# Graph neural network kernel: one gather from halves in six of eight pairs, one transposition behind three products, one copy ahead of a state

## Chip, cores and metric

One Trainium2 chip, one core. The metric is device time in microseconds (us): the median of three runs of the kernel before is 435.34 us (434.63 to 435.43). Lower is better.

## What is computed

There are 16 graphs of 512 nodes with 128 features and a 512 x 512 adjacency each. Two layers follow each other, each added to its input and normalised over the features:

```
x1 = layernorm(x + relu(d * (adj + I) * d @ x @ W.T + b))        d = rowsum(adj + I) ** -0.5
conv = relu(bn2(conv17(relu(bn1(conv1(x1))))) + x1)              17 taps along the nodes
s = x1 @ w_se.T + b_se;  A = exp(-|s_n - s_m| ** 2)              512 x 512 per graph
msg = relu(x1 @ w_msg.T + b_msg);  nmp = A @ msg                 the gather
r, z, n = gates of a GRU with input [conv, nmp] and state x1
out = layernorm(x1 + (1 - z) * n + z * x1)
```

In the kernel the mask `A` of the second layer is `exp(...)`, then multiplied by a tile that holds the adjacency (`mask`, line 1032; see below).

## The kernel before

The graphs are worked on in eight pairs (0 to 7), graph 0 and graph 1 of a pair; the features are mostly on the partitions and the 512 nodes on the free axis. Each engine has its own list of instructions, written out by hand in a function `body(pair, par, first, last)` and held together by semaphores. Nothing else sets the order. `par` alternates, and the tiles `x1T`, `x1h`, `x1l` exist twice, one set for each parity. While pair p goes through its second layer, pair p+1 goes through its first.

**Halves.** A product that shall be nearly as exact as float32 is written by `split3` (line 346) as three products of type float32r: high weight x high value, high weight x low value, low weight x high value. The high half is a copy that rounds (ScalarE), the low half is the whole less the high half (VectorE). The convolutions and all gates go that way: `x1h`/`x1l` for x1, `sig_h`/`sig_l` for the signals of the 17-tap convolution, `xch`/`xcl` for its result, `nmh`/`nml` for the gathered messages. The gather (`gather`, line 480, products on line 485), the product with the adjacency (`aggregate`, line 372, products on 377), its weights (line 383), and the transpositions stay whole float32. The trace counts each whole float32 product as two instructions.

**TensorE's list for a pair** (lines 564 to 609): five parts of the 17-tap convolution with the distance rows, the distances and the transpositions of the old pair between them; gather(0); aggregate(p+1) of graph 0 and 1; aggregate_through(0) (line 383); gather(1); aggregate_through(1); for graph 0 gate R (9 products), the hidden part of gate N (3), `transpose_x1(p+1, 0)` (line 405), gate Z (9), the input part of gate N (6); conv1 and messages of graph 0 of p+1; `transpose_x1(p+1, 1)`; gate R of graph 1; conv1 of graph 1, which waits for `x1l` of graph 1; messages; gate Z and N of graph 1.

**ScalarE's list**: the exponentials (line 769), the messages' relu in place (734), the row sums of the adjacency (`degree`, 664), `conv2_out` (`xch`, 776), the copies of the gathered and aggregated banks, `x1_norm` (line 643), tanh of the gates (788, 792), `x1_out` (copy `x1T`, line 683, and high half `x1h`, line 684, out of PSUM), `conv1_out` (692), `new_state` (tanh, 796), and the high halves of the signals (698).

**VectorE's list** between the masks and the first layer of the next pair: `second_norm` of the old pair, `scale_in(p+1, 0)` (line 918), `combine_mixed(0)` and `(1)` (lines 1067, 1069), `scale_in(p+1, 1)` (918, waits for GpSimd's `dinv`), `xc_lo` twice (1075), `nm_lo(0)` (1080), then for graph 0 of p+1 `first_layer_out` (927, waits for aggregate_through(0)), the sum (934), the statistics (901, 904, 907, 908), `nm_lo(1)`, the same for graph 1. Later come `x1_lo` (line 949, the low half of x1), the gates' products (1090, 1093), `far_signals`, `b2_lo` (968), and `state_out` (1103, 1106).

**GpSimd's list**: reciprocal square roots (1313) and a small product (1327) for the norms, `add_self_loops` (1321: adds the identity to the blocks on the diagonal of the adjacency; TensorE's aggregate waits for it), `degrees` (1313, gives `dinv`), `state_kept` (1360), `near_signals` (1344, 1345).

**SyncE's list**: all loads and stores. The load of the next adjacency waits for `em_ok`, the end of a mask.

Of the kernel before, what the change touches and what calls it, by code (L numbers as in the profile page):

```python
# [76 lines left out]
def gnn_kernel(nc, t, out):  # L77
    ctx = ExitStack()
    with ctx:
# [26 lines left out]
        def two(name, shape, dt=FP32):  # L106
# [28 lines left out]
            sb(name, [P, 2, len(ORDER), PW - 1], FP32R) for name in ("sig_h", "sig_l"))  # L135
        msg = sb("msg", [P, 2, NB, MSG + SE])
        rowsR = sb("rowsR", [P, 2, NB, NB * ROWS])
        rowsL = sb("rowsL", [P, 2, NB, ROWS])
        dL = sb("dL", [P, 2, P], FP32R)
        em_both = sb("em", [P, 2, NB, N])  # L140
        em = [em_both[:, s] for s in range(2)]
        gc = sb("gc", [P, PHASES, 2, PT])
        xch, xcl = two("xch", [P, N], FP32R), two("xcl", [P, N], FP32R)
# [35 lines left out]
        def bank(i):  # L179
# [29 lines left out]

        square_ok, rows_hi, rows_lo, rows_dup, rows_ok, rows_mm, dR_ok, dL_ok, dist_mm, exp_ok, em_ok, nm_mm, nmh_ok, nml_ok = (sem(x) for x in (  # L210
            "square_ok rows_hi rows_lo rows_dup rows_ok rows_mm dR_ok dL_ok dist_mm exp_ok em_ok nm_mm nmh_ok nml_ok").split())

# [132 lines left out]
        def _(pe):  # L345
# [134 lines left out]
            def gather(pair, s):  # L480
# [5 lines left out]
                mm.then_inc(nm_mm, 1)  # L486

            def cols(g):
                return slice(g * D, (g + 1) * D)

            def gate(pair, par, s, g, first, inside=None):

                if g == GATE_R and s == 0 and not first:
                    pe.wait_ge(out_ok, after(pair - 1, 0))
                if g == GATE_R:
                    pe.wait_ge(xch_ok, after(pair, s))
                    pe.wait_ge(xcl_ok, after(pair, s))
                    pe.wait_ge(nmh_ok, after(pair, s))
                    pe.wait_ge(nml_ok, after(pair, s))
                if s == 1:  # L500
                    pe.wait_ge((tr_ok, tz_ok)[g], after(pair, 0))
                split3(bank(g), whhh[:, cols(g)], whhl[:, cols(g)], (x1h[par][s], x1l[par][s]), True, False)
                split3(bank(g), wihh[:, 0, cols(g)], wihl[:, 0, cols(g)], (xch[s][:], xcl[s][:]), False, False)
                if inside is not None:
                    inside()
                split3(bank(g), wihh[:, 1, cols(g)], wihl[:, 1, cols(g)], (nmh[s][:], nml[s][:]), False, True).then_inc((r_mm, z_mm)[g], 1)
# [57 lines left out]
            def body(pair, par, first=False, last=False):  # L564
# [14 lines left out]
                if not last:  # L579
                    aggregate(pair + 1, 0)  # L580
                    aggregate(pair + 1, 1)
                    aggregate_through(pair + 1, 0)
                gather(pair, 1)
                if not last:
# [5 lines left out]
                gate_n_hidden(pair, par, 0, first)  # L590
                if not last:
                    transpose_x1(pair + 1, 0)
                gate(pair, par, 0, GATE_Z, first)
                gate_n_input(pair, 0)
# [44 lines left out]
        def _(act):  # L639
# [91 lines left out]

            def message_out(pair, s):
                act.wait_ge(mb_ok, of_pair(pair, 2 * s + 1, 4))
                nc.scalar.activation(msg[:, s, :, 0:D], msg[:, s, :, 0:D], ACT.Relu).then_inc(msg_ok, 1)

# [62 lines left out]
            def body(pair, par, first=False, last=False):  # L798
# [15 lines left out]
                exps(pair, 1, first)  # L814
                message_out(pair, 0)
                message_out(pair, 1)
                if not last:
                    degree(pair + 1, 1)
                if first:
                    act.wait_ge(staged_in, 16)  # L820
# [19 lines left out]
                if not last:  # L840
                    x1_norm(pair + 1, 1)
                    conv1_out(pair + 1, 0, False)
                new_state(pair, 0)
                if not last:
                    b2_hi(pair + 1, 0, False)
                    x1_out(pair + 1, 1 - par, 1, not first)
                gate_r_out(pair, 1, first)
# [46 lines left out]
        def _(dve):  # L894
# [137 lines left out]
            def mask(pair, s):  # L1032
# [3 lines left out]
                nc.vector.tensor_tensor(em[s], em[s], adjT[s][:], ALU.mult).then_inc(em_ok, 1)  # L1036

            def by_phase(v, half):
                return v.rearrange("p s (i r) -> p r s i", r=PHASES)[:, 2 * half:2 * half + 2]
# [114 lines left out]
            def body(pair, par, first=False, last=False):  # L1154
# [23 lines left out]
                if first:  # L1178
                    weights_lo(CONV2_WEIGHTS, GATE_WEIGHTS)
                combine_mixed(pair, 1)  # L1180
                if not last:
                    scale_in(pair + 1, 1)
                xc_lo(pair, 0)
# [16 lines left out]
                if not last:  # L1200
                    far_signals(pair + 1, 0)
                    b2_lo(pair + 1, 0)
                    x1_lo(pair + 1, 1 - par, 1)
                    message_out(pair + 1, 0, False)
                state_out(pair, 0)
                if not last:
# [102 lines left out]
        def _(pool):  # L1309
# [52 lines left out]
            def body(pair, par, first=False, last=False):  # L1362
                if not first:
                    state_kept(pair - 1, 1, 1 - par)
                if not last:
                    degrees(pair + 1, 0)
                if not first:
                    second_rsqrt(pair - 1, 0)
                    second_rsqrt(pair - 1, 1)
                if not last:  # L1370
                    add_self_loops(pair + 1, 0)
                    degrees(pair + 1, 1)
                    add_self_loops(pair + 1, 1)
                    first_rsqrt(pair + 1, 0)
# [55 lines left out]
```

## Time and profile before

| | |
|---|---|
| median of 3 runs | 435.34 us |
| the profiled execution | 435.29 us, span 433.5 us |
| busy share: TensorE, VectorE, ScalarE, GpSimd | 96%, 82%, 61%, 34% |
| share of TensorE in the chain that ended last | 86% |
| granted clock of TensorE | 0.998 of full speed |

Times below are us from the start of the span. In a timeline the columns are start, duration, engine, line, operation, output<-inputs, shape, and how many instructions the row merges; in brackets the idle time of the engine before it and what ended it. Durations of neighbours overlap a little, as an instruction starts before the one ahead has drained, so that the cost of one in a row of many is the distance between starts. Pair 3 begins its second layer at 186.8 and pair 4 at 236.84.

### The profile page before, as it was taken

Reading aid. Unit: us, or ns where it says so; the run is one execution under the profiler, and the core shown is the slowest. Engines: PE = TensorE matmul, PEld = TensorE weight load, DVE = VectorE, ACT = ScalarE, POOL = GpSimd, SP = SyncE. Lnnn points to the kernel's source line nnn. Section 1 sums busy time; section 2 is a strip of 40 time slices with the busy share of each in tenths; the row PEclk is TensorE's granted clock in tenths of the full one; section 3 lists DMA queues with packets and bytes.
Section 4 is the critical chain, followed back from the end, with each engine's and each line's share of the span. In section 5 each row is a group of like instructions: output and inputs, shape, how many; then the busy total and the mean of one; then the engine's idle time right before and its main releaser. Section 6 shows DMA issues by size and latency. Waiting matters only on the chain.

```text
span 433.5 us, 7032 instructions
## 1 busy us (share of the span) xinstructions
PE 418.1 (96%) x2333; PEld 323.4 (75%) x2333; DVE 353.3 (82%) x894; ACT 265.6 (61%) x538; POOL 145.3 (34%) x160
## 2 busy tenths in 40 slices
PE   7989989999999999999999999999999999999993
PEld 5858737897488956898478975899578984889673
DVE  2488977899679986899689987899878996799845
ACT  3278744765576845776556755768457746666434
POOL 1260142326142171424432271323523252421313
PEclk9999999999999999999999999999999999999999
DMA  8950544016330446107350255305361173000011
GB/s 298 355 174 2 192 124 147 25 57 235 103 119 25 151 141 192 52 1 240 105 166 24 98 194 135 110 2 192 119 183 41 14 273 87 17 2 2 2 50 48
DMA packets 42789, 48.71 MB, mean 112 GB/s; under 512 B 1664, under 2 KB 25856, under 8 KB 42624
## 3 DMA queue, kind: packets, MB, share of 16 engines
q1 hardware_dynamic: 42752, 48.25, 34.4%
q8 instruction: 19, 0.31, 0.3%
q14 instruction: 18, 0.15, 0.1%
HBM read 44.05 MB, written 4.19 MB: 111 GB/s over the span
## 4 chain that ended last, share of the span: by engine, by line
PE 86%; DVE 4%; DMA 3%; ACT 3%; POOL 1%; SPq 1%; issue 1%; DVEq 0%; ACTq 0%; POOLq 0%
PE ps L348 17%; PE ps L349 16%; PE ps L350 16%; PE ps L485 12%; PE ps L377 10%; PE ps L425 3%; PE ps L383 3%; DMA xT<-in_xT 2%; PE ps L561 2%; PE ps L405 2%; PE ps L478 1%; PE ps L435 1%; PE ps L367 1%; DMA adjT<-in_adjT 1%; DVE em L1036 1%; ACT w2h L669 1%
## 5 line engine op out<-in xcount | busy, mean ns | idle before, releaser
L1313 POOL TENSOR_TENSOR rstd<-rstd,neg_half 128x4 f32<-128x4 f32 x32 | 50.8, 1586 | 135.4 <-DVE rstd L907 133.4
L348 PE MATMUL ps<-sig_h,w2h 128*128 128x256 f32 x320 | 92.9, 290 | 0.8 <-issue 0.8
L349 PE MATMUL ps<-sig_l,w2h 128*128 128x256 f32 x320 | 90.8, 284 | 0.0
L350 PE MATMUL ps<-sig_h,w2l 128*128 128x256 f32 x320 | 90.7, 283 | 0.0
L348 PEld LDWEIGHTS ps<-sig_h,w2h 128*128 128x128 f32 x320 | 60.6, 189 | 4.3 <-issue 2.8
L349 PEld LDWEIGHTS ps<-sig_l,w2h 128*128 128x128 f32 x320 | 60.4, 189 | 0.3
L350 PEld LDWEIGHTS ps<-sig_h,w2l 128*128 128x128 f32 x320 | 60.4, 189 | 0.0
L485 PE MATMUL ps<-em,msg 128*128 128x512 f32 x128 | 57.4, 592 | 0.0
L377 PE MATMUL ps<-adjT,yd 128*128 128x512 f32 x112 | 49.6, 594 | 2.2 <-POOL adjT L1321 2.2
L1360 POOL TENSOR_TENSOR gate_tiles<-gate_tiles,x1T 128x512 f32<-128x512 f32 x16 | 23.8, 1490 | 61.8 <-DVE gate_tiles L1099 56.7
L377 PEld LDWEIGHTS ps<-adjT,yd 128*128 128x128 f32 x112 | 20.7, 189 | 30.0 <-issue 22.5
L769 ACT ACTIVATE em<-ps 128x2048 f32<-128x2048 f32 x16 | 30.0, 1875 | 17.7 <-PE ps L478 14.7
L485 PEld LDWEIGHTS ps<-em,msg 128*128 128x128 f32 x128 | 23.2, 190 | 23.5 <-issue 23.5
L776 ACT ACTIVATE xch<-gc 128x512 fp32r<-128x512 f32 x16 | 16.8, 1098 | 38.9 <-DVE gc L1069 38.9
L1036 DVE TENSOR_TENSOR em<-em,adjT 128x2048 f32<-128x2048 f32 x16 | 36.6, 2290 | 2.0 <-ACT em L769 2.0
L664 ACT ACTIVATE adjN<-adjN 128x513 f32<-128x513 f32 x60 | 36.9, 619 | 1.0 <-DMA adjN<-in_adjN 1.0
L1313 POOL TENSOR_TENSOR dinv<-deg,neg_half 128x4 f32<-128x4 f32 x16 | 20.0, 1249 | 46.0 <-ACT adjN L664 41.5
L643 ACT ACTIVATE xN<-xN,shift,rstd 128x128 f32<-128x128 f32 x62 | 25.6, 485 | 14.5 <-POOL shift L1327 14.5
L927 DVE SCALAR_TENSOR_TENSOR yd<-ps,dinv,b_rep 128x128 f32<-128x128 f32 x64 | 17.9, 342 | 19.0 <-PE ps L383 17.1
L643 ACT ACTIVATE mixed<-ps,shift,rstd 128x128 f32<-128x128 f32 x60 | 22.4, 466 | 1.1 <-POOL shift L1327 1.1
L348 PE MATMUL ps<-x1h,whhh 128*128 128x512 f32 (+1 forms) x49 | 21.7, 443 | 0.0
L1321 POOL TENSOR_TENSOR adjT<-adjT,first_weights 128x512 f32<-128x512 f32 x14 | 18.2, 1301 | 8.2 <-DMA adjT<-in_adjT 8.2
(168 smaller groups left out, 966.1 us busy)
## 6 DMA issues: line engine op xcount, KB each, us to landing
adjT<-in_adjT SPq DMA_DIRECT2D x15, 1024.0 KB, 5.5
adjN<-in_adjN SPq DMA_DIRECT2D x14, 1024.0 KB, 5.8
adjT<-in_adjT SPq DMA_DIRECT2D x18, 256.0 KB, 3.7
xN<-in_xN SPq DMA_DIRECT2D x16, 256.0 KB, 2.8
out<-mixed SPq DMA_DIRECT2D x15, 256.0 KB, 2.6
em<-in_w2T SPq DMA_DIRECT2D x1, 1088.0 KB, 10.5
adjN<-in_adjN SPq DMA_DIRECT2D x2, 512.0 KB, 3.9
gate_tiles<-in_staged SPq DMA_DIRECT2D x1, 576.0 KB, 10.1
```

What stands on the lines that cost most here:

```text
L348: nc.tensor.matmul(o, wh, parts[0], start=start, stop=False)
L349: nc.tensor.matmul(o, wh, parts[1], start=False, stop=False)
L350: return nc.tensor.matmul(o, wl, parts[0], start=False, stop=stop)
L377: mm = nc.tensor.matmul(bank(ADJ_BANK[s]), yd[s][:, mb, :], adjT[s][:, mb, :], start=mb == 0, stop=mb == NB - 1)
L485: mm = nc.tensor.matmul(bank(GATHER_BANK[s]), msg[:, s, b, 0:D], em[s][:, b, :], start=b == 0, stop=b == NB - 1)
L643: i = nc.scalar.activation(out_[:, b, :], src[:, b, :], ACT.Identity, bias=sh[:, b:b + 1], scale=rs[:, b:b + 1])
L664: i = nc.scalar.activation(adjN[:, b, :], adjN[:, b, :], ACT.Copy, accum_out=deg[s][:, b:b + 1])
L769: nc.scalar.activation(em[s].rearrange("p a b -> p (a b)"), ps[:, 4:8, :].rearrange("p a b -> p (a b)"), ACT.Exp, scale=2.0).then_inc(exp_ ...
L1036: nc.vector.tensor_tensor(em[s], em[s], adjT[s][:], ALU.mult).then_inc(em_ok, 1)
L1313: nc.gpsimd.tensor_tensor(out_, src, neg_half[:, 0:out_.shape[1]], ALU.pow).then_inc(done, 1)
L1321: nc.gpsimd.tensor_tensor(self_loops[s], self_loops[s], ident.unsqueeze(1).to_broadcast([P, NB, P]), ALU.add).then_inc(loops_ok, 1)
L1360: nc.gpsimd.tensor_tensor(kept[s], kept_factor[s], x1T[par][s], ALU.mult).then_inc(kept_ok, 1)
```

## The change

In pairs 1 to 6 (the second to the seventh) the gather of graph 1 is made of halves: 12 float32r products in place of 4 whole float32 ones. For this ScalarE writes the messages' relu into a new tile `msg_h` (the same instruction with another output) and copies the masked `em` of graph 1 into `em_h`, in two instructions of 128x1024; `em_h` is the pair of tiles `x1h` and `x1l` of the other parity, which nobody reads at that time. VectorE gets `message_lo` (one instruction, 128x512) and `mask_lo` (two of 128x1024, into the tile `sig_h`, after all parts of the convolution have read it). TensorE waits for both before the gather of graph 1.

Order: on VectorE `scale_in(p+1, 1)` moves ahead of `combine_mixed(1)`, behind which the new low halves stand, ahead of `xc_lo`. On GpSimd `degrees(p+1, 1)` and `add_self_loops(p+1, 0)` move between the two `second_rsqrt`, and `add_self_loops(p+1, 1)` behind the second of them. In pairs 0 to 6 `transpose_x1(p+1, 0)` moves from ahead of gate Z to behind the first three of its nine products; on ScalarE `x1_out(p+1, 1)` moves from behind `new_state(0)` and `b2_hi(0)` to ahead of them; on VectorE `b2_lo(p+1, 0)` moves from ahead of `x1_lo(p+1, 1)` to behind `message_out(p+1, 0)`.

```diff
+        msg_h, msg_l = (sb(name, [P, NB, D], FP32R) for name in ("msg_h", "msg_l"))
+        em_l = sig_h[:].rearrange("p s k i -> p (s k i)")[:, 0:NB * N].rearrange("p (b n) -> p b n", b=NB)
+        def em_h(par):
+            return x1h_pair[1 - par], x1l_pair[1 - par]
...
+            def gather_halves(pair, par):
+                pe.wait_ge(eml_ok, pair)
+                pe.wait_ge(msgl_ok, pair)
+                for b in range(NB):
+                    mm = split3(bank(GATHER_BANK[1]), msg_h[:, b, :], msg_l[:, b, :], (em_h(par)[b // 2][:, b % 2, :], em_l[:, b, :]),
+                                b == 0, b == NB - 1)
+                mm.then_inc(nm_mm, 1)
...
                 split3(bank(g), whhh[:, cols(g)], whhl[:, cols(g)], (x1h[par][s], x1l[par][s]), True, False)
+                if early is not None:
+                    early()
...
-                gather(pair, 1)
+                if first or last:
+                    gather(pair, 1)
+                else:
+                    gather_halves(pair, par)
...
-                if not last:
-                    transpose_x1(pair + 1, 0)
-                gate(pair, par, 0, GATE_Z, first)
+                gate(pair, par, 0, GATE_Z, first, None, None if last else lambda: transpose_x1(pair + 1, 0))
...
-                nc.scalar.activation(msg[:, s, :, 0:D], msg[:, s, :, 0:D], ACT.Relu).then_inc(msg_ok, 1)
+                nc.scalar.activation(msg_h[:] if halves else msg[:, s, :, 0:D], msg[:, s, :, 0:D], ACT.Relu).then_inc(msg_ok, 1)
+            def mask_hi(pair, par):
+                act.wait_ge(em_ok, after(pair, 1))
+                act.wait_ge(in_mm, after(pair - 1, 1))
+                for h in range(2):
+                    i = nc.scalar.activation(em_h(par)[h][:], em[1][:, 2 * h:2 * h + 2, :], ACT.Copy)
+                i.then_inc(emh_ok, 1)
...
                 if not last:
                     degree(pair + 1, 1)
+                if not first and not last:
+                    mask_hi(pair, par)
...
                     conv1_out(pair + 1, 0, False)
+                    x1_out(pair + 1, 1 - par, 1, not first)
                 new_state(pair, 0)
                 if not last:
                     b2_hi(pair + 1, 0, False)
-                    x1_out(pair + 1, 1 - par, 1, not first)
...
+            def mask_lo(pair, par):
+                dve.wait_ge(emh_ok, pair)
+                dve.wait_ge(c2_mm, of_pair(pair, 4, 5))
+                for h in range(2):
+                    i = nc.vector.tensor_tensor(em_l[:, 2 * h:2 * h + 2, :], em[1][:, 2 * h:2 * h + 2, :], em_h(par)[h][:].bitcast(FP32), ALU.subtract)
+                i.then_inc(eml_ok, 1)
+            def message_lo(pair):
+                dve.wait_ge(msg_ok, after(pair, 1))
+                nc.vector.scalar_tensor_tensor(msg_l[:], msg[:, 1, :, 0:D], 0.0, msg_h[:].bitcast(FP32), ALU.max, ALU.subtract).then_inc(msgl_ok, 1)
...
+                elif not last:
+                    scale_in(pair + 1, 1)
                 combine_mixed(pair, 1)
-                if not last:
-                    scale_in(pair + 1, 1)
+                if first:
+                    scale_in(1, 1)
+                elif not last:
+                    message_lo(pair)
+                    mask_lo(pair, par)
                 xc_lo(pair, 0)
...
                     far_signals(pair + 1, 0)
-                    b2_lo(pair + 1, 0)
                     x1_lo(pair + 1, 1 - par, 1)
                     message_out(pair + 1, 0, False)
+                    b2_lo(pair + 1, 0)
...
-                if not first:
+                if first:
+                    add_self_loops(1, 0)
+                    degrees(1, 1)
+                    add_self_loops(1, 1)
+                else:
                     second_rsqrt(pair - 1, 0)
+                    if not last:
+                        degrees(pair + 1, 1)
+                        add_self_loops(pair + 1, 0)
                     second_rsqrt(pair - 1, 1)
-                if not last:
-                    add_self_loops(pair + 1, 0)
-                    degrees(pair + 1, 1)
-                    add_self_loops(pair + 1, 1)
+                    if not last:
+                        add_self_loops(pair + 1, 1)
```

## Rows read from the trace of the kernel before

**Rows 1.** The page: busy time of TensorE, and the last chain by engine.

```profile
PE 418.1 (96%) x2333; PEld 323.4 (75%) x2333; DVE 353.3 (82%) x894; ACT 265.6 (61%) x538; POOL 145.3 (34%) x160
...
PE 86%; DVE 4%; DMA 3%; ACT 3%; POOL 1%; SPq 1%; issue 1%; DVEq 0%; ACTq 0%; POOLq 0%
```

**Rows 2.** By stretch: PE, PEld, DVE, ACT, POOL busy; clock, DMA share, GB/s.

```profile
186.80:236.84 50.04, 50.01 (x279) 38.53 (x278) 42.91 (x108) 32.33 (x66) 18.21 (x18) 1.00 0.37 116
```

**Rows 3.** Timeline of TensorE around the gather of graph 1, pair 3.

```profile
207.91 7.03 PE L377 MATMUL ps<-adjT,yd 128*128 128x512 f32 x16
214.78 1.05 PE L383 MATMUL ps<-first_weights,xT 128*128 128x128 f32 x8
215.67 3.60 PE L485 MATMUL ps<-em,msg 128*128 128x512 f32 x8
219.10 1.05 PE L383 MATMUL ps<-first_weights,xT 128*128 128x128 f32 x8
219.91 0.48 PE L348 MATMUL ps<-x1h,whhh 128*128 128x512 f32 x1
220.23 0.40 PE L349 MATMUL ps<-x1l,whhh 128*128 128x512 f32 x1
```

**Rows 4.** Timeline of TensorE: both transpositions of x1, and conv1 of graph 1.

```profile
222.79 0.60 PE L405 MATMUL ps<-first_weights,xN 128*128 128x128 f32 x4
...
228.29 0.60 PE L405 MATMUL ps<-first_weights,xN 128*128 128x128 f32 x4
...
230.58 0.40 PE L350 MATMUL ps<-nmh,wihl 128*128 128x512 f32 x1
231.00 0.47 PE L348 MATMUL ps<-x1h,w1h 128*128 128x512 f32 x1
```

**Rows 5.** Timeline of ScalarE, 208 to 229.

```profile
208.31 2.09 ACT L776 ACTIVATE xch<-gc 128x512 fp32r<-128x512 f32 x2 [4.94 <-DVE gc L1069]
...
220.84 1.65 ACT L643 ACTIVATE xN<-xN,shift,rstd 128x128 f32<-128x128 f32 x4 [0.94 <-POOL shift L1327]
...
223.43 0.60 ACT L683 ACTIVATE x1T<-ps 128x512 f32<-128x512 f32 x1 [0.37 <-PE ps L405]
223.92 0.59 ACT L684 ACTIVATE x1h<-ps 128x512 fp32r<-128x512 f32 x1
...
228.30 0.71 ACT L796 ACTIVATE gate_tiles<-gate_tiles,columns 128x512 f32<-128x512 f32 x1
```

**Rows 6.** Timeline of VectorE, 207 to 231.

```profile
207.14 1.13 DVE L1069 TENSOR_TENSOR gc<-gc,gate_tiles 128x512 f32<-128x512 f32 x1
209.19 1.76 DVE L918 TENSOR_TENSOR yd<-xN,dinv 128x512 f32<-128x512 f32 x1 [0.91 <-POOL dinv L1313]
210.87 2.00 DVE L1075 SCALAR_TENSOR_TENSOR xcl<-gc,xch 128x512 fp32r<-128x512 f32 x2
212.79 0.68 DVE L1080 TENSOR_TENSOR nml<-ps,nmh 128x512 fp32r<-128x512 f32 x1
215.95 1.12 DVE L927 SCALAR_TENSOR_TENSOR yd<-ps,dinv,b_rep 128x128 f32<-128x128 f32 x4 [2.48 <-PE ps L383]
...
230.21 0.69 DVE L949 TENSOR_TENSOR x1l<-x1T,x1h 128x512 fp32r<-128x512 f32 x1 [0.34 <-ACT x1h L684]
```

**Rows 7.** Timeline of GpSimd, 206 to 211.

```profile
206.46 1.27 POOL L1321 TENSOR_TENSOR adjT<-adjT,first_weights 128x512 f32<-128x512 f32 x1
...
209.13 1.27 POOL L1321 TENSOR_TENSOR adjT<-adjT,first_weights 128x512 f32<-128x512 f32 x1
```

**Rows 8.** By source line: durations in ns, min/median/max.

```profile
L1036 DVE TENSOR_TENSOR em<-em,adjT x16: 2282/2290/2304, 45.0 to 400.6; 128x2048 f32<-128x2048 f32 x16
...
L968 DVE TENSOR_TENSOR sig_l<-hP,sig_h x16: 279/284/509, 31.5 to 385.1; 128x132 fp32r<-128x132 f32 x16
L968 DVE TENSOR_TENSOR sig_l<-mixed,sig_h x16: 696/700/709, 43.8 to 392.0; 128x528 fp32r<-128x528 f32 x16
...
L918 DVE TENSOR_TENSOR yd<-xN,dinv x14: 680/685/1769, 48.4 to 359.3; 128x512 f32<-128x512 f32 x14
```

More of the change, by code:

```diff
@@ L208, in gnn_kernel @@
             "b2h_ok nearh_ok farh_ok mixedh_ok b2l_ok nearl_ok farl_ok mixedl_ok").split())
-        square_ok, rows_hi, rows_lo, rows_dup, rows_ok, rows_mm, dR_ok, dL_ok, dist_mm, exp_ok, em_ok, nm_mm, nmh_ok, nml_ok = (sem(x) for x in (
-            "square_ok rows_hi rows_lo rows_dup rows_ok rows_mm dR_ok dL_ok dist_mm exp_ok em_ok nm_mm nmh_ok nml_ok").split())
+        square_ok, rows_hi, rows_lo, rows_dup, rows_ok, rows_mm, dR_ok, dL_ok, dist_mm, exp_ok, em_ok, emh_ok, eml_ok, msgl_ok, nm_mm, nmh_ok, nml_ok = (sem(x) for x in (
+            "square_ok rows_hi rows_lo rows_dup rows_ok rows_mm dR_ok dL_ok dist_mm exp_ok em_ok emh_ok eml_ok msgl_ok nm_mm nmh_ok nml_ok").split())
         c2_mm, b2_out_ok, gc_step, xch_ok, xcl_ok = (sem(x) for x in "c2_mm b2_out_ok gc_step xch_ok xcl_ok".split())
@@ L486, in gather, with gate @@
                 mm.then_inc(nm_mm, 1)
+            def gather_halves(pair, par):
[5 more added lines that the diff above has]
+                mm.then_inc(nm_mm, 1)
             def cols(g):
                 return slice(g * D, (g + 1) * D)
-            def gate(pair, par, s, g, first, inside=None):
+            def gate(pair, par, s, g, first, inside=None, early=None):
                 if g == GATE_R and s == 0 and not first:
@@ L730, in rows_out, with message_out @@
                 nc.scalar.activation(dR[1][:], bank(5), ACT.Copy).then_inc(dR_ok, 1)
-            def message_out(pair, s):
+            def message_out(pair, s, halves):
                 act.wait_ge(mb_ok, of_pair(pair, 2 * s + 1, 4))
-                nc.scalar.activation(msg[:, s, :, 0:D], msg[:, s, :, 0:D], ACT.Relu).then_inc(msg_ok, 1)
+                nc.scalar.activation(msg_h[:] if halves else msg[:, s, :, 0:D], msg[:, s, :, 0:D], ACT.Relu).then_inc(msg_ok, 1)
[5 more added lines that the diff above has]
+                i.then_inc(emh_ok, 1)
             def state_factor_end():
@@ L814, in body @@
                 exps(pair, 1, first)
-                message_out(pair, 0)
-                message_out(pair, 1)
+                message_out(pair, 0, False)
+                message_out(pair, 1, not first and not last)
                 if not last:
                     degree(pair + 1, 1)
+                if not first and not last:
+                    mask_hi(pair, par)
                 if first:
```

## The prediction

> **What bounds the kernel now.** I read the page first: TensorE is busy for 96% of the span and makes 86% of the chain that ended last [rows 1]. Busy shares hide where an engine waits, so next came the busy time by stretches cut at the pairs: pair 3 takes 50.04 us, of which TensorE is busy 50.01, VectorE 42.91, ScalarE 32.33, at the full clock, 1.00 [rows 2]. The five other pairs with the same work look the same. So in a pair every product taken off TensorE shortens the kernel, as long as the next engine keeps up; VectorE with 7.1 us to spare is the one to watch. The timelines then show the single places. The gather of graph 1 is four whole float32 products, eight instructions [rows 3]. One small gap is left: the last product of gate R of graph 1 starts at 230.58, the next at 231.00 [rows 4], 0.42 us where such products follow each other every 0.23. It ends 0.10 after `x1l` of graph 1 is done, 230.21 + 0.69 = 230.90 [rows 6]. So conv1 waits there some 0.19 us for VectorE, once in each of pairs 0 to 6 (seven such gaps, 0.18 to 0.20).
>
> **The gather on TensorE.** From the start of aggregate_through(0) to that of aggregate_through(1) it is 219.10 - 214.78 = 4.32 us [rows 3]. In the new order the products of the gather are the same kind that gates use. From 220.23 to 222.79 there lie 11 starts [rows 3, 4]: 0.233 us each. The first one after whole float32 products takes 0.32 (219.91 to 220.23), and it starts 0.81 after the aggregate_through ahead (219.10 to 219.91) [rows 3]. New distance: 0.81 + 0.32 + 11 x 0.233 = 3.69 us. Gain 0.63 us a pair, in six pairs 3.8. Behind float32r products a whole float32 one starts without loss, as the transposition at 222.79 does. Bounds of this term: 0.60 and 0.67.
>
> **The transposition behind three products** adds nothing to TensorE: it stands among float32r products before and after. It pays only by its hour. `x1_norm` ends at 220.84 + 1.65 = 222.49 and TensorE asks for it at 222.79 [rows 4, 5], 0.30 later. That end hangs on aggregate_through(0), which is ahead of the gather and doesn't come earlier in relation to it, while TensorE would come 0.63 earlier: without the move it would stand some 0.35 us. With it, it comes at 222.79 - 0.63 + 3 x 0.233 = 222.86, with 0.36 in hand. `x1l` of graph 0 is late by 0.07 then, and conv1 of graph 0 still has twelve products between: 2.52 us for nine (below) and 0.70 for three more, against 2.55 for `x1l`. That costs nothing.
>
> **The copy ahead of the new state.** Transposition to `x1l`, from the chain of graph 0 that waits for nothing else: 0.64 until `x1T` starts, 0.49 to the start of `x1h`, 0.59 for it [rows 4, 5], 0.04 and 0.69 on VectorE [rows 6], 0.10 to TensorE: 2.55 us. TensorE's own way from the transposition at 228.29 over nine products is 2.52 (to 230.58 + 0.23) [rows 4]. So 0.03 of the 0.19 is left, a gain of 0.16 in seven pairs, 1.1 us. Without the reorder the gap would grow by the 0.63 that TensorE gains, as ScalarE has `new_state` (0.71) ahead of that copy [rows 5]. What is late instead: `new_state` of graph 0 by about 0.5 us beside its old hour; `state_out`, which reads it, stands behind `x1_lo` and the messages on VectorE, and is covered by them. The high half `b2_hi` goes with it, and its low half `b2_lo` was moved behind them too: 0.28 us at most [rows 8] that now stands in VectorE's full stretch. Bounds of the term: 0 and 1.3 for seven pairs.
>
> **What VectorE gets.** `message_lo` is like `x1_lo`, 0.69 [rows 6]. A `mask_lo` of 1024 elements lies between the 528 (0.70) and the 2048 ones (2.29) [rows 8]: 0.70 + 496/1520 x 1.59 = 1.22. Each overlaps the next by 0.08, as 209.19 + 1.76 against 210.87 shows [rows 6]: 0.61 + 1.14 + 1.14 = 2.9 us a pair. Their due time on TensorE is the gather of graph 1, at 215.1 to 215.7, and they are through at about 212.5 to 213.5: no wait there. But `xc_lo`, `nm_lo(0)` and the first layer of the next pair are queued behind them. The stretch has free: 0.91 ahead of 209.19, which goes away because `dinv` comes earlier and `scale_in` stands ahead of a combination, and 2.48 ahead of 215.95 [rows 6]. 3.39 - 2.9 leaves 0.5.
>
> **Collisions with GpSimd.** `scale_in` takes 1.76 at 209.19 where its median is 0.685 [rows 6, 8], and `add_self_loops` began at 209.13 [rows 7]: 1.08 lost. The 1.13 of line 1069 at 207.14 lies beside the other `add_self_loops` (206.46 to 207.73) [rows 6, 7], where one of its size takes 0.69 (line 949) [rows 6]: 0.44 lost. In the new order both of GpSimd's adds lie beside VectorE instructions with two inputs in SBUF. I count two full losses, 2.16 in place of 1.52, which leaves 0.5 - 0.64 = -0.14. VectorE also reaches this stretch later in relation to TensorE: TensorE is 0.79 earlier a pair, VectorE 0.79 less the 0.28 of `b2_lo`, so 0.25 to 0.28 less. Together about 0.4 us late at `first_layer_out(0)`, against the 0.36 in hand at the transposition less some 0.06 for the signal. I take 0.1 us a pair lost, 0.6 in all; the ends are 0 (the two adds miss the two-input instructions as now) and 1.2 a pair (one more full loss).
>
> **What costs nothing.** ScalarE's two copies of `em`: at most twice the 0.59 of a 512 copy each, 2.4 us, into the 4.94 that it idles ahead of 208.31 [rows 5]. The relu keeps its instruction. GpSimd does the same work; the second `second_rsqrt` comes some 2 us later, and its reader, the output norm of graph 1, stands behind the output norm of graph 0 and the copy of aggregate(1), whose products end at 214.8 [rows 3]. SyncE's list and what its loads wait for (`em_ok`) are unchanged. The tail is pair 7, unchanged.
>
> **A rule beside the rows.** The blocked `scale_in` shows that one engine's instruction waits for the other's. The Trainium skill (SBUF — State Buffer, Who interferes with whom) says that a VectorE instruction with two SBUF inputs and a GpSimd one that reads SBUF exclude each other, for the whole length of whichever started first; by that rule, the trace agrees (1.08 of an add of 1.27). It speaks against this change, as `message_lo` and `mask_lo` have two SBUF inputs each and the add of graph 1 lands beside them; how much is the slower rival below.
>
> **Sum.** 3.8 + 1.1 - 0.6 = 4.3 us. The profiled execution took 435.29, which gives 431.0; the median of the runs is 435.34, 0.05 above it, and gives 431.0 too. A pair goes from 50.04 to about 49.35.
>
> **Rivals.**
> (a) *Part of the gain is lost in small waits*, for `x1N` of graph 0, or for the add of self loops of graph 0: that one ended at 207.73 [rows 7], and aggregate(0) starts at 207.91 [rows 3]; `degrees` is now ahead of it, a root of the norm behind it. For it: both margins are under 0.4 us. Against: VectorE's later work has idle spots where it catches up. Waits of 0.3 to 0.6 a pair: 4.9 - 6 x 0.45 = 2.2 us of gain, 433.1. Chance 0.18.
> (b) *VectorE takes over and the gain is gone*: 0.7 to 1.0 us a pair lost at the transposition: 434.5 to 436.1. It needs half a collision more than I count. Chance 0.08.
> (c) *Slower*: a third full collision. The add of graph 1 waits for its 1 MB load, or gets through only between the pieces of `mask_lo`, so VectorE loses another 1.08 behind 210. Then `first_layer_out(0)` is 1.5 late, TensorE stands 1.2 at the transposition against a gain of 0.79: +0.4 in six pairs, less 0.16 in pair 0, 437.5. It turns from gain to loss where VectorE is over 1.1 us late at line 927. Against: the load is there by about the time that GpSimd reaches it now as before. This is what the page's rule would make of an unlucky order. Chance 0.08.
> (d) *The products don't run faster than whole ones*: 435.5 or so. The gates' rows speak against it. Chance 0.01.
> Forecast, 430.2 to 432.2: 0.65.
>
> **How the numbers follow.** A measurement of this kernel tells about 0.2% (0.87 us) from no change. Faster by more: the forecast, (a), and a small part of (b), 0.84. Within: most of (b) and (d), 0.08. Slower: (c) and the edge of (b), 0.08. The range reaches from both small terms at their best (4.0 + 1.3 - 0.1 = 5.2 us, 430.1) up over most of (a), 433.3; what is left out is the rest of (a), (b), (c) and (d), under 0.2.
>
> **What would show it.** Right: the gather of graph 1 as 12 products in some 2.8 us, aggregate_through(1) 3.69 after aggregate_through(0); pairs of 49.2 to 49.5 us with TensorE busy throughout; the gap ahead of conv1 of graph 1 down to 0.23 to 0.26 between starts; VectorE's idle time ahead of line 927 down from 2.48 to nearly none; ScalarE's idle time ahead of line 776 shorter by 2 us. Wrong: TensorE waiting on line 405 for `x1_norm` or on line 377 for GpSimd, or on the first product of the gather for `em_l`; VectorE's two-input instructions at 1.7 us and more in more than two places a pair.

## The result, and the profile after

The changed kernel takes 430.73 us (median of 4 runs, 429.96 to 431.55) where the kernel before takes 434.99 (4 runs): ratio 0.9896, 95% interval 0.9875 to 0.9916. The profiled execution took 430.90 with a span of 429.1 us, 4.4 less than the 433.5 before. The page of the changed kernel, to hold against [rows 1]:

```profile
PE 413.9 (96%) x2357; PEld 328.3 (77%) x2357; DVE 368.7 (86%) x912; ACT 276.3 (64%) x550; POOL 144.3 (34%) x160
```

VectorE works 15.4 us more, TensorE 4.2 less. The busy time of each engine over two pairs (pair 3 from its dist_rows on, and the next), against [rows 2]; columns as there:

```profile
187.21:236.50 49.29, 49.29 (x285) 39.35 (x284) 45.43 (x111) 34.19 (x69) 17.80 (x18) 1.00 0.38 118
236.50:285.77 49.27, 49.27 (x284) 39.35 (x283) 45.41 (x111) 34.14 (x69) 17.82 (x18) 1.00 0.37 118
```

A pair is 0.77 us shorter and TensorE is busy for all of it. Between the starts of the distance rows in pair 1 and in pair 7 there are six whole pairs: 88.50 to 388.80 before, 88.67 to 384.28 after, 50.05 and 49.27 us each. That length is read to some 0.01 us in one execution, where the median of a few runs moves by half a microsecond. So the experiments below are judged by it first.

TensorE around the gather of graph 1, against [rows 3]:

```profile
213.39 1.05 PE L390 MATMUL ps<-first_weights,xT 128*128 128x128 f32 x8
214.20 0.48 PE L355 MATMUL ps<-x1h,msg_h 128*128 128x512 f32 x1
...
216.87 0.40 PE L357 MATMUL ps<-x1l,msg_l 128*128 128x512 f32 x1
217.10 1.05 PE L390 MATMUL ps<-first_weights,xT 128*128 128x128 f32 x8
...
221.47 0.60 PE L412 MATMUL ps<-first_weights,xN 128*128 128x128 f32 x4
...
226.28 0.60 PE L412 MATMUL ps<-first_weights,xN 128*128 128x128 f32 x4
...
228.56 0.39 PE L357 MATMUL ps<-nmh,wihl 128*128 128x512 f32 x1
228.82 0.47 PE L355 MATMUL ps<-x1h,w1h 128*128 128x512 f32 x1
```

The two aggregate_through are 3.71 us apart in place of 4.32: the gather saves 0.61. The gap ahead of conv1 of graph 1 is 0.26 between starts in place of 0.42 [rows 4]: 0.16 to 0.17 saved. Together they are the 0.78 of a pair, so nothing else on TensorE's way through it got longer or shorter. VectorE in the same stretch, against [rows 6]:

```profile
203.81 0.74 DVE L1107 SCALAR_TENSOR_TENSOR gc<-ps,bn_fac,gc 128x512 f32<-128x512 f32 x1
204.59 1.17 DVE L1109 TENSOR_TENSOR gc<-gc,gate_tiles 128x512 f32<-128x512 f32 x1
205.68 0.68 DVE L947 TENSOR_TENSOR yd<-xN,dinv 128x512 f32<-128x512 f32 x1
...
207.06 1.69 DVE L1109 TENSOR_TENSOR gc<-gc,gate_tiles 128x512 f32<-128x512 f32 x1
208.67 0.68 DVE L1076 SCALAR_TENSOR_TENSOR msg_l<-msg,msg_h 128x512 fp32r<-128x512 f32 x1
209.27 1.22 DVE L1071 TENSOR_TENSOR sig_h<-em,x1h 128x1024 fp32r<-128x1024 f32 x1
210.41 1.22 DVE L1071 TENSOR_TENSOR sig_h<-em,x1l 128x1024 fp32r<-128x1024 f32 x1
...
214.56 1.12 DVE L956 SCALAR_TENSOR_TENSOR yd<-ps,dinv,b_rep 128x128 f32<-128x128 f32 x4 [0.41 <-PE ps L390]
```

The new instructions cost what was read off for them (0.68, 1.22, 1.22). The wait for `dinv` (0.91) is gone. Two instructions are stretched by GpSimd's adds, 1.17 and 1.69 where 0.69 is their own time, and 0.41 us of idle time is left ahead of line 956. The adds, against [rows 7]:

```profile
203.94 1.27 POOL L1366 TENSOR_TENSOR adjT<-adjT,first_weights 128x512 f32<-128x512 f32 x1
...
206.93 1.27 POOL L1366 TENSOR_TENSOR adjT<-adjT,first_weights 128x512 f32<-128x512 f32 x1
```

And ScalarE: `x1_norm` ends at 219.46 + 1.65 = 221.11, 0.36 ahead of the transposition at 221.47, and the copy of graph 1 starts 0.63 after its transposition.

```profile
208.78 2.14 ACT L803 ACTIVATE xch<-gc 128x512 fp32r<-128x512 f32 x2 [4.90 <-DVE gc L1109]
...
219.46 1.65 ACT L662 ACTIVATE xN<-xN,shift,rstd 128x128 f32<-128x128 f32 x4 [1.56 <-POOL shift L1372]
...
226.91 0.60 ACT L702 ACTIVATE x1T<-ps 128x512 f32<-128x512 f32 x1 [0.52 <-PE ps L412]
```

One sign that the prediction named did not come. ScalarE's idle time ahead of `xch` (line 776 before, 803 now) was to be 2 us shorter; it is 4.90 in place of 4.94 [rows 5]. The two copies of `em` do take 2.0 us of ScalarE ahead of it, but `xch` waits for VectorE's combination, which now stands behind `scale_in(p+1, 1)`: in relation to TensorE's gather(0) it starts 1.85 later than before. Nothing that TensorE needs is late by it.

**The account of the 4.4 us.** Six pairs give 4.69, pair 0 gives 0.21 (52.68 to 52.47). The opening took 0.38 more in this execution (dist_rows of pair 0 at 36.20, 35.82 before) and the tail 0.12 more. The opening holds loads, and among the twelve further profiles below, all with the same opening, it lies anywhere from 35.06 to 37.68, so those 0.38 are scatter and no cost of the change.

### The profile page after: what moved, and what is told of

Read it like the earlier page. It is cut to its first block, busy times and chain, and to the rows that moved or that the text cites. A ratio compares the mean times of both kernels' runs of the same rounds, so it can differ in the third digit from the quotient of the medians.

```text
span 429.1 us, 7122 instructions
## 1 busy us (share of the span) xinstructions
PE 413.9 (96%) x2357; PEld 328.3 (77%) x2357; DVE 368.7 (86%) x912; ACT 276.3 (64%) x550; POOL 144.3 (34%) x160
## 4 chain that ended last, share of the span: by engine, by line
PE 85%; DMA 6%; DVE 3%; ACT 3%; POOL 1%; SPq 1%; issue 1%; ACTq 0%; POOLq 0%; DVEq 0%
PE ps L355 18%; PE ps L356 18%; PE ps L357 18%; PE ps L384 10%; PE ps L492 7%; PE ps L432 3%; PE ps L390 3%; DMA em<-in_w2T 3%; DMA mixed<-in_adjN 2%; PE ps L579 2%; PE ps L412 2%; PE ps L485 1%; PE ps L442 1%; DMA adjT<-in_adjT 1%; ACT w2h L688 1%; DVE em L1065 1%
## 5 line engine op out<-in xcount | busy, mean ns | idle before, releaser
L1358 POOL TENSOR_TENSOR rstd<-rstd,neg_half 128x4 f32<-128x4 f32 x32 | 48.8, 1526 | 132.9 <-DVE rstd L936 131.0
L492 PE MATMUL ps<-em,msg 128*128 128x512 f32 x80 | 35.8, 592 | 0.0
L1358 POOL TENSOR_TENSOR dinv<-deg,neg_half 128x4 f32<-128x4 f32 x16 | 17.2, 1077 | 45.9 <-ACT adjN L683 41.5
L492 PEld LDWEIGHTS ps<-em,msg 128*128 128x128 f32 x80 | 14.5, 189 | 14.9 <-issue 14.9
L1366 POOL TENSOR_TENSOR adjT<-adjT,first_weights 128x512 f32<-128x512 f32 x14 | 20.0, 1426 | 9.3 <-DMA adjT<-in_adjT 9.2
L978 DVE TENSOR_TENSOR x1l<-x1T,x1h 128x512 fp32r<-128x512 f32 x16 | 11.6, 728 | 11.4 <-ACT x1h L703 11.4
```

The lines of the kernel that those rows point to most:

```text
L492: mm = nc.tensor.matmul(bank(GATHER_BANK[s]), msg[:, s, b, 0:D], em[s][:, b, :], start=b == 0, stop=b == NB - 1)
L1358: nc.gpsimd.tensor_tensor(out_, src, neg_half[:, 0:out_.shape[1]], ALU.pow).then_inc(done, 1)
L1366: nc.gpsimd.tensor_tensor(self_loops[s], self_loops[s], ident.unsqueeze(1).to_broadcast([P, NB, P]), ALU.add).then_inc(loops_ok, 1)
```

## The experiments

Each kernel is the changed one with the edit shown. "Pair" is the mean length of pairs 1 to 6 in its trace. Medians are of 4 to 12 runs; ratios are to the kernel before on the same chip, with 95% intervals. The rows come from several chips, so between two of them the ratio and the pair say more than the medians.

| kernel | us | ratio (interval) | pair |
|---|---|---|---|
| before, after | 434.99, 430.73 | 0.9896 (0.9875 to 0.9916) | 50.05, 49.27 |
| transposition back | 432.64 | 0.9950 (0.9928 to 0.9972) | 49.70 |
| copy back | 431.59 | 0.9916 (0.9891 to 0.9941) | 49.43 |
| moves alone | 434.50 | 0.9979 (0.9960 to 0.9998) | 49.88 |
| halves alone | 434.14 | 0.9969 (0.9954 to 0.9985) | 49.87 |
| one more piece | 434.11 | 0.9958 (0.9941 to 0.9975) | 49.83 |
| two more pieces | 441.03 | 1.0130 (1.0102 to 1.0158) | 51.10 |
| small pieces | 430.16 | 0.9873 (0.9854 to 0.9893) | 49.27 |
| old order | 431.89 | 0.9903 (0.9885 to 0.9921) | 49.48 |
| pair 0 too | 431.06 | 0.9928 (0.9909 to 0.9947) | 49.27 |
| the change again | 430.55 | 0.9908 (0.9893 to 0.9922) | 49.40 |
| pair 0 behind weights | 429.97 | 0.9885 (0.9861 to 0.9909) | 49.27 |
| the change, third time | 429.85 | 0.9877 (0.9853 to 0.9901) | 49.27 |

**1. Transposition back.**

```diff
-                gate(pair, par, 0, GATE_Z, first, None, None if last else lambda: transpose_x1(pair + 1, 0))
+                if not last:
+                    transpose_x1(pair + 1, 0)
+                gate(pair, par, 0, GATE_Z, first)
```

> The changed kernel with transpose_x1(p+1, 0) back ahead of gate Z. In the changed kernel the transposition starts at 221.47 and x1_norm ends at 221.11; without the three products TensorE asks at 220.77. Theory: TensorE waits some 0.35 to 0.40 us there in pairs 1 to 6 and not in pair 0; pairs of 49.6 to 49.7 us in place of 49.27, 2.1 to 2.4 us slower than the changed kernel, 432.8 to 433.2. Rival: the wait is swallowed by the gap ahead of conv1 of graph 1 or by nothing being late, no difference (430.7).

A pair is 0.43 us longer, and 432.64 is 0.2 below the range named. The wait stands where it was expected, here in the timeline of TensorE, pair 3:

```profile
218.77 1.05 PE L390 MATMUL ps<-first_weights,xT 128*128 128x128 f32 x8
222.83 0.65 PE L412 MATMUL ps<-first_weights,xN 128*128 128x128 f32 x4 [0.21 <-ACT xN L664]
223.24 0.48 PE L355 MATMUL ps<-x1h,whhh 128*128 128x512 f32 x1
```

From aggregate_through(1) to the transposition it is 4.06 here, and 221.47 - 217.10 - 0.69 (three products) = 3.68 with nothing waited for: 0.38. The bracket shows only 0.21, since TensorE is counted busy until the tail of its last product has drained; for a wait of this size the distance of starts is the measure. The other 0.05 stands right behind it: the product after the transposition starts 0.41 after it here (222.83 to 223.24), and 0.35 after it in the changed kernel, where nothing was waited for. So the wait costs 0.43 in all. The move is worth 2.6 of the 4.7 us of six pairs.

**2. Copy back.**

```diff
                     conv1_out(pair + 1, 0, False)
-                    x1_out(pair + 1, 1 - par, 1, not first)
                 new_state(pair, 0)
                 if not last:
                     b2_hi(pair + 1, 0, False)
+                    x1_out(pair + 1, 1 - par, 1, not first)
...
+                    b2_lo(pair + 1, 0)
                     x1_lo(pair + 1, 1 - par, 1)
                     message_out(pair + 1, 0, False)
-                    b2_lo(pair + 1, 0)
```

> The changed kernel with x1_out(p+1, 1) back behind new_state(0) and b2_hi(0), and b2_lo(p+1, 0) back ahead of x1_lo(p+1, 1). Theory as the prediction put it: the gap ahead of conv1 grows by the 0.19 it had and the 0.63 that TensorE gains, 0.8 us a pair, seven pairs, 5 us slower than the changed kernel, 436. Rival: new_state and conv1_out hang on TensorE and come as much earlier as the transposition does, so that only the old gap comes back: starts 0.42 to 0.45 apart ahead of conv1, 0.16 to 0.2 us a pair, 1.1 to 1.4 us slower, 431.9 to 432.1.

The rival holds: 0.16 us a pair, and starts 0.43 apart ahead of conv1. The prediction's sentence that the gap would grow by TensorE's 0.63 is wrong. The copy, timeline of ScalarE, with TensorE's transposition of that kernel at 226.66:

```profile
223.88 0.69 ACT L819 ACTIVATE gate_tiles<-ps,gbias 128x512 f32<-128x512 f32 x1 [0.30 <-PE ps L357]
...
227.49 0.58 ACT L702 ACTIVATE x1T<-ps 128x512 f32<-128x512 f32 x1
```

It starts 0.83 after the transposition, as before (229.12 there against 228.29), and not later. ScalarE works in a row, without idle time, from the tanh of gate Z (line 819, 223.88) to the copy, and that tanh waits for TensorE's products of gate Z. It starts 2.78 ahead of the transposition here, and 2.78 ahead of it in the kernel before (225.51 against 228.29). The whole row comes earlier with TensorE; only what hangs on something that TensorE's gain doesn't move gets late.

**3. Moves alone.**

```diff
-                if first or last:
-                    gather(pair, 1)
-                else:
-                    gather_halves(pair, par)
+                gather(pair, 1)
...
-                message_out(pair, 1, not first and not last)
+                message_out(pair, 1, False)
-                if not first and not last:
-                    mask_hi(pair, par)
...
-                elif not last:
-                    message_lo(pair)
-                    mask_lo(pair, par)
```

> The changed kernel with the gather of graph 1 whole in every pair and none of the work for the halves; all moves stay. Theory: what is left of the gain is the gap ahead of conv1 of graph 1, 0.16 us in seven pairs, 1.1 us: 433.9, pairs of 49.87 to 49.90 us. Rival: the moves on VectorE and GpSimd are worth something by themselves (over 1.5 us), or the copy's move is worth nothing (435.0).

A pair is 49.88: 0.17 below the kernel before, the small gap and nothing else. Its median of 434.50 lies 0.6 above what was expected; its runs scatter from 433.23 to 436.42, and I trust the length of the pair more. The moves on VectorE and GpSimd are worth nothing where there are no halves to pay for.

**4. Halves alone.** Both diffs of 1 and 2 together.

> The changed kernel with both moves around x1 undone (transposition ahead of gate Z, x1_out and b2_lo in their old places). Theory: the gather is 0.61 us shorter in six pairs, of which 0.35 to 0.40 come back as a wait for x1_norm at the transposition; the gap ahead of conv1 is as before. Gain over the kernel before 0.2 to 0.25 us a pair, 1.2 to 1.5 us, 433.6, pairs of 49.8. Rival: the halves give their whole 3.7 us without the moves, 431.3.

A pair is 49.87, 0.18 below the kernel before. The halves save 0.61 on TensorE and 0.43 of it is lost at the transposition again (0.37 ahead of it, 0.06 behind it). So halves without the two moves around x1 give 0.18, moves without halves 0.17, and both together 0.78: the transposition's move earns only once the gather is shorter, and the gather's gain is kept only by that move.

**5 and 6. One and two more pieces.** The added subtractions write what the first piece of `mask_lo` then writes again, each behind a semaphore of their own, `again`; n stands for 1 in one kernel and 2 in the other:

```diff
+                for k in range(n):
+                    nc.vector.tensor_tensor(em_l[:, 0:2, :], em[1][:, 0:2, :], em_h(par)[0][:].bitcast(FP32), ALU.subtract).then_inc(again, 1)
+                    dve.wait_ge(again, (pair - 1) * n + k + 1)
                 for h in range(2):
```

> The changed kernel with one more subtraction of 128x1024 ahead of the two of mask_lo, computed for nothing; 1.2 us more on VectorE a pair. Theory: VectorE has 0.41 idle at first_layer_out(0) and the transposition has 0.36 less some 0.06 in hand, together 0.7; the rest, 0.5 us a pair, is a wait of TensorE at the transposition: 3 us slower than the changed kernel, 433.7. Rival: VectorE is the bound already, 1.2 us a pair, 7 us slower.

> The same with two more subtractions, 2.4 us more on VectorE a pair. Theory: past the margin every microsecond costs one, 1.7 us a pair, 10 us slower than the changed kernel, 441, and slower than the kernel before; VectorE then doesn't idle at first_layer_out(0) and TensorE waits 1.7 us for x1_norm. Rival: TensorE starts to wait elsewhere (for em_l at the gather), and it costs more.

The first costs 0.56 us a pair, the second 1.27 more, as much as it takes on VectorE (1.25 from start to start). So the changed kernel has about 0.7 us of VectorE's time in hand a pair, in two parts: the 0.41 idle ahead of line 956 and the rest of the 0.36 at the transposition. With two pieces nothing is left of either, and TensorE waits for `x1_norm`:

```profile
218.64 0.68 DVE L1124 TENSOR_TENSOR nml<-ps,nmh 128x512 fp32r<-128x512 f32 x1
219.24 1.12 DVE L957 SCALAR_TENSOR_TENSOR yd<-ps,dinv,b_rep 128x128 f32<-128x128 f32 x4
```

```profile
225.82 0.65 PE L413 MATMUL ps<-first_weights,xN 128*128 128x128 f32 x4 [1.60 <-ACT xN L663]
```

That kernel is slower than the one before, and the one with one piece is not. The point where the gain turns into a loss lies between them, by an estimate from the lengths of their pairs at 0.7 + 0.8 = 1.5 us more of VectorE's time, or 1.4 collisions of 1.08. It also speaks against halves for graph 0 as well: if its 2.9 us more on VectorE cost what the pieces do, that is some 2.2 a pair to save 0.61. This is an estimate and was not tried; the low halves of graph 0 would stand in an earlier stretch than the one measured here.

**7. Small pieces.**

```diff
-                    i = nc.vector.tensor_tensor(em_l[:, 2 * h:2 * h + 2, :], em[1][:, 2 * h:2 * h + 2, :], em_h(par)[h][:].bitcast(FP32), ALU.subtract)
+                    i = nc.vector.tensor_tensor(em_l[:, 2 * h:2 * h + 2, 0:16], em[1][:, 2 * h:2 * h + 2, 0:16], em_h(par)[h][:, :, 0:16].bitcast(FP32), ALU.subtract)
```

> The changed kernel with the two subtractions of mask_lo over 16 of every 512 columns, so that the other columns of em_l hold old signals; it leaves out nearly all of mask_lo, some 2 us of VectorE a pair. Theory: VectorE costs nothing in the changed kernel, no difference within 0.2%, pairs of 49.27 us; VectorE idles about 2.3 us ahead of first_layer_out(0). Rival: the changed kernel loses to VectorE what the prediction allowed, 0.1 us a pair, which would come back: pairs of 49.17.

Most of `em_l` holds old signals here, so the kernel's output is not that of the layer; only its time is used. A pair is 49.27 to the hundredth, with VectorE idle ahead of the first layer, and the median is within 0.2% of the changed kernel's:

```profile
214.20 1.12 DVE L956 SCALAR_TENSOR_TENSOR yd<-ps,dinv,b_rep 128x128 f32<-128x128 f32 x4 [1.96 <-PE ps L390]
```

So `mask_lo`, 2.1 of the 2.9 us that VectorE gets, costs nothing in the changed kernel. The 0.6 us that the prediction took off for it aren't there.

**8. Old order** of GpSimd, and `scale_in(p+1, 1)` behind the combination:

```diff
-                elif not last:
-                    scale_in(pair + 1, 1)
                 combine_mixed(pair, 1)
...
                 elif not last:
+                    scale_in(pair + 1, 1)
                     message_lo(pair)
...
+                    second_rsqrt(pair - 1, 1)
                     if not last:
-                        degrees(pair + 1, 1)
                         add_self_loops(pair + 1, 0)
-                    second_rsqrt(pair - 1, 1)
-                    if not last:
+                        degrees(pair + 1, 1)
                         add_self_loops(pair + 1, 1)
```

> The changed kernel with the old order of GpSimd, and with scale_in(p+1, 1) behind combine_mixed(1) and ahead of the new low halves. Theory: VectorE waits again some 0.9 us for dinv and is some 0.7 us late at first_layer_out(0), of which 0.3 are covered at the transposition: 0.3 to 0.4 us a pair, 2 us slower than the changed kernel, 432.8. Rival: the order is worth nothing (430.7), or far more, as aggregate(1) waits for the second add of self loops.

A pair is 49.48, 0.21 longer, where 0.3 to 0.4 were expected; 431.89 is 1.2 above the changed kernel. The wait for `dinv` is back, and the collision with `scale_in`:

```profile
207.79 1.76 DVE L947 TENSOR_TENSOR yd<-xN,dinv 128x512 f32<-128x512 f32 x1 [0.91 <-POOL dinv L1357]
...
214.88 1.11 DVE L956 SCALAR_TENSOR_TENSOR yd<-ps,dinv,b_rep 128x128 f32<-128x128 f32 x4
```

Line 956 starts with no idle time. TensorE loses in two places, in five of the six pairs (49.48 to 49.57; the sixth takes 49.25). Pair 3 is 0.25 longer. Of that, 0.10 stands at the transposition: it starts 4.41 after aggregate_through(1) in place of 4.37, and the next product 0.41 after it in place of 0.35. The other 0.15 stands at aggregate(0), which doesn't read what the moved `scale_in` writes: from gather(0) to aggregate_through(0) it is 10.45 in place of 10.30. The load of its weights waits for GpSimd's add of graph 0, which ends at 205.07 + 1.27 = 206.34; in the changed kernel that load starts at 206.10 and waits for nothing.

```profile
206.38 0.30 PEld L384 LDWEIGHTS ps<-adjT,yd 128*128 128x128 f32 x2 [0.71 <-POOL adjT L1365]
```

This is the wait for the add of graph 0 that rival (a) of the prediction names. The changed kernel escapes it by GpSimd's new order. The experiment undoes that order and the place of `scale_in` at once, so the two shares are read from the trace and were not tried one by one.

**9. Pair 0 too.** The conditions `not first` of the new instructions are dropped and the semaphores' counts raised by one; in pair 0 `scale_in(1, 1)` stays behind the combination, ahead of the low halves.

```diff
-                if first or last:
+                if last:
                     gather(pair, 1)
...
-                if not first and not last:
+                if not last:
                     mask_hi(pair, par)
...
                 if first:
                     scale_in(1, 1)
-                elif not last:
+                if not last:
                     message_lo(pair)
```

> The changed kernel with the gather of graph 1 from halves in pair 0 as well. There VectorE idles 0.57 us ahead of xc_lo and 2.35 ahead of first_layer_out(0), 2.9 in all, as much as the three new instructions cost. Theory: the whole gain of one gather, 0.6 us, with pair 0 at 51.9 in place of 52.47 and 430.1 in all beside the changed kernel's 430.7. Rival: GpSimd's add of self loops at 59.6 collides with them once more than now (1.1 us), TensorE waits at the transposition, and it is worth 0.2 or nothing.

Neither: pair 0 took 53.04, 0.57 longer than the changed kernel's. In it ScalarE's copies of `em` stand ahead of the high halves of the gate weights, and VectorE waits for those. Behind that wait it meets GpSimd's add of 59.20, which stretches the combination (1.67 in place of 0.69). Each of the two makes it about 1.0 us late; it reaches `scale_in(1, 1)` 2.0 late, and TensorE waits for that:

```profile
57.21 0.96 DVE L1298 SCALAR_TENSOR_TENSOR wihl<-gate_tiles,wihh 128x768 fp32r<-128x768 f32 x1 [2.02 <-ACT wihh L688]
...
59.34 1.67 DVE L1110 TENSOR_TENSOR gc<-gc,gate_tiles 128x512 f32<-128x512 f32 x1
60.93 0.68 DVE L948 TENSOR_TENSOR yd<-xN,dinv 128x512 f32<-128x512 f32 x1
```

```profile
61.76 3.67 PE L384 MATMUL ps<-adjT,yd 128*128 128x512 f32 x8 [1.68 <-DVE yd L948]
```

The gather itself was as short as elsewhere (3.71 between the two aggregate_through). Counted from the start of the pair, TensorE comes to aggregate_through(0) 0.94 later than in the changed kernel, saves 0.62 at the gather, and loses 0.25 at the transposition. The expectation had no cost for ScalarE's copies; what is queued behind them was overlooked.

**10. The change again.**

> The changed kernel as it is, to stand beside the others: 430.7 us, within 0.2%, pairs of 49.27 us in its trace, and a span that differs from that of its first profile by what the loads of the opening take.

The median agrees. But in the profiled execution one pair took 50.09, the others 49.25 to 49.28. In that pair the load of the adjacency came late, GpSimd's add waited for it and then for VectorE, and aggregate(1) waited for the add:

```profile
306.05 1.94 POOL L1366 TENSOR_TENSOR adjT<-adjT,first_weights 128x512 f32<-128x512 f32 x1 [1.70 <-DMA adjT<-in_adjT]
```

```profile
308.04 3.70 PE L384 MATMUL ps<-adjT,yd 128*128 128x512 f32 x8 [0.54 <-POOL adjT L1366]
```

The same add hit the second piece of `mask_lo` (306.77, 2.29 in place of 1.22), and that cost nothing. So a late load costs TensorE 0.8 us in a pair now and then; it was seen in one of the 18 such pairs of three profiles of this kernel. A load that is less late shows in the first profile of the changed kernel, pair 5, and cost nothing (49.25 for the pair):

```profile
306.31 1.69 POOL L1366 TENSOR_TENSOR adjT<-adjT,first_weights 128x512 f32<-128x512 f32 x1 [0.81 <-DMA adjT<-in_adjT]
```

```profile
306.78 2.30 DVE L1071 TENSOR_TENSOR sig_h<-em,x1h 128x1024 fp32r<-128x1024 f32 x1
```

The second combination, which this add stretches in other pairs, took its own 0.69 there, and 0.39 us of idle time was left ahead of line 956. The late add moved a collision and brought no third one.

**11 and 12. Pair 0 behind the weights**, and the change beside it. Experiment 11 is experiment 9 with the copies (`mask_hi`) moved from ahead of the high halves of the weights to behind them:

```diff
                     weights_hi(CONV2_WEIGHTS, GATE_WEIGHTS)
+                if not last:
+                    mask_hi(pair, par)
                 conv2_out(pair, 0, first)
```

> As the kernel with halves in pair 0 as well, but in pair 0 ScalarE's two copies of em stand behind the high halves of the gate weights, which VectorE waited 2.02 us for in the other order. Theory: that wait goes, the second scale_in is on time (59.6 in place of 60.93), and the gather's 0.6 us are a gain: pair 0 at 51.9 to 52.0 where the changed kernel has 52.47, 430.1 in all. Rival: GpSimd's second add of self loops waits for its load in that pair whatever the order, and VectorE's three new instructions collide with it; pair 0 stays at 52.4 or more.

> The changed kernel once more on the same chip as the one before in this list, to compare them: 430.6 us, pairs of 49.27 us, unless a load of the adjacency comes late for GpSimd in one pair, which then takes up to 50.1.

Pair 0 takes 52.13 beside 52.49 for the change: 0.36 of the expected 0.5 to 0.6. `scale_in(1, 1)` is on time again (60.14). The rest is a collision of `message_lo` with the add (1.76 in place of 0.68), which leaves line 957 with no idle time and costs TensorE 0.30 at the transposition, out of the 0.66 that the gather saves there:

```profile
60.74 1.76 DVE L1077 SCALAR_TENSOR_TENSOR msg_l<-msg,msg_h 128x512 fp32r<-128x512 f32 x1
```

In the medians, 429.97 and 429.85, a gain of 0.36 can't be seen. It is no version that is shown to beat the changed kernel.

## Why the prediction was right, and where it wasn't

- *What bounds the kernel.* TensorE, in every pair. Experiment 7 shows it for the changed kernel: 2.1 us less on VectorE change nothing.
- *The gather*: 0.63 forecast, 0.61 measured. The Trainium skill (FP8 and Floating Point Precision, TensorE Precision Notes) has a true FP32 product as four passes. The rows agree: four such products of 512 columns take 3.43 us [rows 3], which as 16 passes makes 0.214 each, and a float32r product takes 0.233.
- *The transposition*: without the move a wait of 0.35 was forecast, 0.38 measured ahead of it and 0.06 behind it, 0.43 in the length of a pair; 0.36 in hand with it, as forecast.
- *The copy ahead of the new state*: 0.16 in seven pairs, measured 0.16 to 0.17. Its working had a wrong sentence beside the right sum: without the move the gap stays at 0.43 and doesn't grow (experiment 2).
- *VectorE's new work*: 2.9 us forecast; 208.67 to 211.54 is 2.87. Taking 2.1 of it away gains nothing; the 0.6 of `message_lo` was not taken away.
- *Collisions with GpSimd*: a step that failed. I counted two full losses of 1.08. Measured are 0.48 and 1.00, no more than before [rows 6], because the first add was under way already and held VectorE only for its rest. With that, the -0.14 is +0.5. The prediction put VectorE some 0.4 us late, and it was 0.41 early. The 0.6 us taken off were not lost.
- *ScalarE's idle time* ahead of `xch`: forecast 2 us shorter, measured 0.04 shorter. The prediction set the copies against that idle time and left out that `xch` waits for a combination which the change moves back. It cost nothing.
- *The sum.* 431.0 against 430.73. The six pairs and pair 0 gave 4.9, all of the two terms, where the sum had 4.3; the profiled execution nonetheless shows 4.4, by 0.5 of scatter in opening and tail. The nearness of the number is in part luck; the length of a pair was forecast as 49.35 and is 49.27.
- *Rivals.* (a) happens at times: a late load, 0.8 us in one pair (experiment 10), for the add of graph 1 and not of graph 0. The margin of the add of graph 0, put at under 0.4 us, is larger: it ends at 203.94 + 1.27 = 205.21, and aggregate(0) starts at 206.52. With the old order it is gone and costs 0.15 in pair 3 (experiment 8). (b) and (c) name losses of 0.7 to 1.0 and of 1.2 us a pair; a loss begins with 0.7 us more on VectorE, so by an estimate from experiments 5 and 6 they need 1.4 to 1.7 and 1.9 us more. The late load that (c) counts on moved a collision and added none (experiment 10). (d) doesn't hold. One figure of (b) is off by its own sum: 1.0 us a pair lost gives 436.4, not 436.1.
- *The rule beside the rows.* VectorE instructions with two inputs in SBUF are held up while an add runs, also `mask_lo` (2.29 and 2.30 in place of 1.22). The combination's other instruction, line 1107, has one of its inputs in PSUM; it took 0.74 at 203.81, beside the add of 203.94, and 0.74 at 206.28 with hardly any add beside it. By the Trainium skill (SBUF — State Buffer, Who interferes with whom) whichever starts first keeps the other out; the trace agrees, with the addition that what is lost is only the rest of the add (0.48 at 204.59 against the full 1.08).

## What to carry to other kernels

Where one engine is busy all the time, list what becomes late when it gets faster: anything that hangs on a point ahead of the saving stays where it is, and anything that hangs on a point behind it moves along. Here 0.43 of 0.61 us would have gone back at one transposition, and a move worth nothing by itself kept them. Where an engine beside the bound gets work, dummy work added in steps shows what it has in hand: here the first piece cost 0.56 us of its 1.25 and the second all of it.

## What was not expected of the hardware

A wait seen in the profile as 0.21 us between a product and the transposition behind it was 0.38 by the distance of starts, and the product behind that transposition came another 0.06 late. The opening, all loads and the same code, differed by 2.6 us between profiled executions (35.06 to 37.68), more than half of the gain of this change. A load of 1 MB that is late by 1.7 us reached TensorE as 0.8 us, through GpSimd.
